# A recurrence of thirty steps: operations on 256 columns at once, and a loop body of four passes

## The edit

Sum, silu, square and scaling of a slot now each work on all 256 columns. The centring matrix and the weights stand side by side in one tile of 256 columns, so each half of silu's result is loaded once and multiplied by both. The semaphore of the centred halves is gone: the squares wait for the semaphore of the joint products. The first two passes are written out, and the loop runs seven times over four passes.

```diff
+AHEAD = 2
+BODY = 4
-        f_w = sb("f_w", [P, P])
+        f_cw = sb("f_cw", [P, 2 * P])
-        def centred(k):
-
-            return ps[:, k, 0:P]
+        def products(g):
+
+            return ps[:, (2, 3, 6, 7)[g], :].rearrange("p (k m w) -> p k m w", k=2, m=2)
+
+        def centred(g):
+
+            return products(g)[:, :, 0, :].rearrange("p k (h d) -> p k h d", h=HALVES)
 
         def mapped(g):
-            return ps[:, (2, 3, 6, 7)[g], 0:GC]
+
+            return products(g)[:, :, 1, :].rearrange("p k (h d) -> p k h d", h=HALVES)
...
+            def product(s, t, k):
+                pe.wait_ge(f_gate_ready, s + 1)
+                return mm(products(t)[:, k, :, :].rearrange("p m w -> p (m w)"), half_group(f_gate, t, k), f_cw[:, :])
+
             def slot(s, t, ending=False):
                 if not ending:
-
-                    for k in range(2):
-                        pe.wait_ge(f_gate_ready, s * 2 + k + 1)
-                        mm(centred(k), half_group(f_gate, t, k), C("center")).then_inc(f_centred, 1)
+                    product(s, t, 0)
                 if runs(s, 2, ending, t):
...
                         last = nc.tensor.transpose(state_ps(g)[:, k * P:(k + 1) * P], half_group(f_tok, g, k), C("ident"))
                     last.then_inc(f_turned, 1)
                 if not ending:
-                    for k in range(2):
-                        last = mm(mapped(t)[:, k * P:(k + 1) * P], half_group(f_gate, t, k), f_w[:, :])
-                    last.then_inc(f_mapped, 1)
-
-            for t in range(NG):
-                slot(t, t)
-            with pe.Fori(1, ITERS) as i:
-                for t in range(NG):
-                    slot(i * NG + t, t)
+                    product(s, t, 1).then_inc(f_mapped, 1)
+
+            for s in range(AHEAD * NG):
+                slot(s, s % NG)
+            with pe.Fori(0, (ITERS - AHEAD) // BODY) as i:
+                for r in range(BODY * NG):
+                    slot(i * (BODY * NG) + (AHEAD * NG + r), r % NG)
...
                     g = (t - 1) % NG
-                    for k in range(2):
-                        act.wait_ge(f_centred, s * 2 + k - 1)
-                        A_(f_squares[:, 4 * g + 2 * k:4 * g + 2 * k + 2, 0:D], centred(k).rearrange("p (h d) -> p h d", h=HALVES),
-                           ACT.Square).then_inc(f_squared, 1)
+                    act.wait_ge(f_mapped, s)
+                    A_(f_squares[:, 4 * g:4 * g + 4, 0:D].rearrange("p (k h) d -> p k h d", k=2), centred(g),
+                       ACT.Square).then_inc(f_squared, 1)
                 if not ending:
-                    for k in range(2):
-                        act.wait_ge(f_mid_ready, s * 2 + k + 1)
-                        A_(half_group(f_gate, t, k), half_group(f_mid, t, k), ACT.Silu, scale=1.0 / NORM_GAIN).then_inc(f_gate_ready, 1)
+                    act.wait_ge(f_mid_ready, s + 1)
+                    A_(group(f_gate, t), group(f_mid, t), ACT.Silu, scale=1.0 / NORM_GAIN).then_inc(f_gate_ready, 1)
...
                     dve.wait_ge(f_tanh_ready, s + 1)
-                    for k in range(2):
-                        STT(half_group(f_mid, t, k), state_ps(t)[:, k * P:(k + 1) * P], f_c_gain[:, 0:1], half_group(f_tanh, t, k),
-                            ALU.add, ALU.add).then_inc(f_mid_ready, 1)
+                    STT(group(f_mid, t), state_ps(t), f_c_gain[:, 0:1], group(f_tanh, t), ALU.add, ALU.add).then_inc(f_mid_ready, 1)
```

More of the change, by code:

```diff
@@ L333, in build @@
         f_rstd = sem("f_rstd")
-        f_centred = sem("f_centred")
         f_mapped = sem("f_mapped")
@@ L542, in _, with power @@
             pool.wait_ge(pool_order, 2)
[L544 to L547, removed]
+            def power(s, g):
+                pool.wait_ge(f_summed, s + 1)
+                nc.gpsimd.tensor_tensor(f_rstd_sb[:, g, :], f_sumsq[:, g, :], minus_half[:, :], ALU.pow).then_inc(f_rstd, 1)
+            for s in range(AHEAD * NG):
+                power(s, s % NG)
+            with pool.Fori(0, (ITERS - AHEAD) // BODY) as i:
+                for r in range(BODY * NG):
+                    power(i * (BODY * NG) + (AHEAD * NG + r), r % NG)
             nc.gpsimd.memset(euler[:, :], math.e).then_inc(euler_set, 1)
@@ L1135, in slot @@
                     g = (t - 1) % NG
-                    for k in range(2):
-                        act.wait_ge(f_centred, s * 2 + k - 1)
-                        A_(f_squares[:, 4 * g + 2 * k:4 * g + 2 * k + 2, 0:D], centred(k).rearrange("p (h d) -> p h d", h=HALVES),
-                           ACT.Square).then_inc(f_squared, 1)
+                    act.wait_ge(f_mapped, s)
+                    A_(f_squares[:, 4 * g:4 * g + 4, 0:D].rearrange("p (k h) d -> p k h d", k=2), centred(g),
+                       ACT.Square).then_inc(f_squared, 1)
                 if not ending:
-                    for k in range(2):
-                        act.wait_ge(f_mid_ready, s * 2 + k + 1)
-                        A_(half_group(f_gate, t, k), half_group(f_mid, t, k), ACT.Silu, scale=1.0 / NORM_GAIN).then_inc(f_gate_ready, 1)
[L1145 to L1149, removed]
+                    act.wait_ge(f_mid_ready, s + 1)
+                    A_(group(f_gate, t), group(f_mid, t), ACT.Silu, scale=1.0 / NORM_GAIN).then_inc(f_gate_ready, 1)
+            for s in range(AHEAD * NG):
+                slot(s, s % NG)
+            with act.Fori(0, (ITERS - AHEAD) // BODY) as i:
+                for r in range(BODY * NG):
+                    slot(i * (BODY * NG) + (AHEAD * NG + r), r % NG)
             slot(ITERS * NG, 0, True)
@@ L1348, in _ @@
             dve.wait_ge(late_weights_in, 16)
-            order.did(TS(f_w[:, :], bank(4)[:, 0:P], NORM_GAIN * D ** 0.5, None, ALU.mult, ALU.bypass))
+            order.did(V.tensor_copy(f_cw[:, 0:P], C("center")))
+            order.did(TS(f_cw[:, P:2 * P], bank(4)[:, 0:P], NORM_GAIN * D ** 0.5, None, ALU.mult, ALU.bypass))
             order.did(TT(f_c[:, :], bank(4)[:, P:P + 1], W("ffn_b"), ALU.add))
@@ L1474, in slot @@
                     dve.wait_ge(f_tanh_ready, s + 1)
-                    for k in range(2):
-                        STT(half_group(f_mid, t, k), state_ps(t)[:, k * P:(k + 1) * P], f_c_gain[:, 0:1], half_group(f_tanh, t, k),
-                            ALU.add, ALU.add).then_inc(f_mid_ready, 1)
+                    STT(group(f_mid, t), state_ps(t), f_c_gain[:, 0:1], group(f_tanh, t), ALU.add, ALU.add).then_inc(f_mid_ready, 1)
                 if runs(s, 1, ending, t):
                     g = (t - 1) % NG
-                    dve.wait_ge(f_squared, s * 2)
+                    dve.wait_ge(f_squared, s)
                     V.tensor_reduce(f_sumsq[:, g, :], f_squares[:, 4 * g:4 * g + 4, :], AX.X, ALU.add).then_inc(f_summed, 1)
@@ L1486, in slot @@
                     TT(group(f_tok, g).rearrange("p (j h d) -> p j h d", j=2, h=HALVES),
-                       mapped(g).rearrange("p (j h d) -> p j h d", j=2, h=HALVES),
+                       mapped(g),
                        f_rstd_sb[:, g, :].rearrange("p (j h) -> p j h", j=2).unsqueeze(3).broadcast_to([P, 2, HALVES, D]), ALU.mult).then_inc(f_scaled, 1)
[L1490 to L1494, removed]
+            for s in range(AHEAD * NG):
+                slot(s, s % NG)
+            with dve.Fori(0, (ITERS - AHEAD) // BODY) as i:
+                for r in range(BODY * NG):
+                    slot(i * (BODY * NG) + (AHEAD * NG + r), r % NG)
             for t in range(2):
```

## The computation

```python
def step(h, _):
    h = h + 0.01 * jnp.tanh(h)
    h = h * jax.nn.sigmoid(h)
    h = _layernorm(h, ln_w, ln_b)
    h = jnp.einsum('bsc,dc->bsd', h, W) + b
    return (h, None)
x, _ = jax.lax.scan(step, x, None, length=30)
```

## The kernel as it stood

| | before |
|---|---|
| median of 3 runs | 514.59 us (514.35 to 517.07) |
| profiled execution, its own time | 515.66 us |
| span of its profile | 513.5 us |
| PE busy | 454.7 us (89%) |
| DVE busy | 332.7 us (65%) |
| ACT busy | 335.4 us (65%) |
| POOL busy | 154.2 us (30%) |
| granted TensorE clock, mean | 0.99 |

### One profiled run, no edit

One profiled execution on the slowest core, in us unless ns is written; L12 is line 12 of the kernel. 1 busy time (PEld: TensorE's weight loads), 2 busy tenths in 40 slices (PEclk: granted clock), 3 DMA queues, 4 the chain that ended last, 5 costly groups with the idle time before them and its releaser, 6 DMA issues.

```text
span 513.5 us, 10006 instructions
## 1 busy us (share of the span) xinstructions
PE 454.7 (89%) x3064; PEld 287.0 (56%) x3064; DVE 332.7 (65%) x886; ACT 335.4 (65%) x883; POOL 154.2 (30%) x160
## 2 busy tenths in 40 slices
PE   2689988888898889887899999999999988789996
PEld 1533325453352442532788888888888854455323
DVE  2266734372462652734789989998998957956664
ACT  1024763557548656566899999999999966116662
POOL 4700300200000000000477777777777732002000
PEclk9999999998999999989999999999999999989999
DMA  6358200000000000000000000000000000000641
GB/s 258 107 190 271 61 2 0 1 0 19 16 12 6 16 18 16 0 0 0 1 0 0 0 0 0 0 0 0 0 0 0 0 1 2 3 1 0 142 110 41
DMA packets 13393, 16.59 MB, mean 32 GB/s; under 512 B 3168, under 2 KB 12192, under 8 KB 13120
## 3 DMA queue, kind: packets, MB, share of 16 engines
q1 hardware_dynamic: 12720, 15.00, 10.0%
q10 hardware_dynamic: 144, 1.22, 0.6%
q0 software_dynamic: 512, 0.13, 0.2%
HBM read 15.70 MB, written 0.66 MB: 32 GB/s over the span
## 4 chain that ended last, share of the span: by engine, by line
issue 46%; POOL 22%; PE 22%; DVE 4%; ACT 3%; DMA 2%; POOLq 1%; ACTq 0%
PE ps L565 22%; POOL f_rstd_sb L547 18%; POOL ids L529 3%; DMA ids<-id_table,idx 1%; DVE act_h L1227 1%; ACT squares L1035 1%; POOL wide L539 1%; DMA idx<-token_idx 1%; ACT logs L1040 1%; DVE space L1233 1%; DVE space L1227 1%; POOLq L546 1%; POOLq L544 0%; DVE space L1230 0%; DVE norm_tmp L1233 0%
## 5 line engine op out<-in xcount | busy, mean ns | idle before, releaser
L547 POOL TENSOR_TENSOR f_rstd_sb<-f_sumsq,minus_half 128x4 f32<-128x4 f32 x120 | 120.8, 1007 | 201.7 <-DVE f_sumsq L1481 201.7
L565 PE MATMUL ps<-ct,space 128*128 128x128 f32 x496 | 91.6, 308 | 4.2 <-ACT space L1143 1.6
L1233 DVE SCALAR_TENSOR_TENSOR space<-ps,f_c_gain,space 128x128 f32<-128x128 f32 x240 | 73.2, 347 | 18.0 <-ACT space L1133 10.9
L565 PEld LDWEIGHTS ps<-ct,space 128*128 128x128 f32 x496 | 68.6, 188 | 17.2 <-ACT space L1143 10.3
L565 PE MATMUL ps<-f_w,space 128*128 128x128 f32 x480 | 73.2, 275 | 0.0
L1143 ACT ACTIVATE space<-space 128x128 f32<-128x128 f32 x240 | 68.2, 310 | 2.7 <-DVE space L1233 0.4
L565 PEld LDWEIGHTS ps<-f_w,space 128*128 128x128 f32 x480 | 63.0, 192 | 0.0
L1138 ACT ACTIVATE f_squares<-ps 128x128 f32<-128x128 f32 x240 | 61.6, 278 | 0.3 <-PE ps L565 0.3
L1133 ACT ACTIVATE space<-ps,f_c 128x256 f32<-128x256 f32 x120 | 55.5, 462 | 3.8 <-PE ps L565 1.2
L799 PE MATMUL ps<-ct,space 128*128 128x128 f32 x240 | 52.0, 298 | 1.2 <-DVE space L1227 1.2
L1227 DVE TENSOR_TENSOR space<-ps,f_rstd_sb 128x256 f32<-128x256 f32 x120 | 49.8, 415 | 0.8 <-POOL f_rstd_sb L547 0.8
(11 more groups left out here) (241 smaller groups left out, 665.0 us busy)
## 6 DMA issues: line engine op xcount, KB each, us to landing
space<-id_dram SPq DMA_DIRECT2D x5, 768.0 KB, 6.0
wide<-share_dram SPq DMA_DIRECT2D x12, 256.0 KB, 6.7
wide<-id_dram SPq DMA_DIRECT2D x3, 768.0 KB, 10.9
ct<-consts ACTq DMA_DIRECT2D x1, 1192.0 KB, 5.7
wt<-weights SPq DMA_DIRECT2D x1, 1150.0 KB, 8.4
la<-layer_a SPq DMA_DIRECT2D x4, 225.5 KB, 2.5
lb<-layer_b SPq DMA_DIRECT2D x4, 194.5 KB, 2.4
space<-id_dram SPq DMA_DIRECT2D x3, 256.0 KB, 4.3
```

What stands on the lines that cost most here:

```text
L547: nc.gpsimd.tensor_tensor(f_rstd_sb[:, g, :], f_sumsq[:, g, :], minus_half[:, :], ALU.pow).then_inc(f_rstd, 1)
L565: return nc.tensor.matmul(o, l, r, start=start, stop=stop, **kw)
L1233: return V.scalar_tensor_tensor(out=o, in0=a, scalar=s, in1=b, op0=op0, op1=op1)
```

## Expected

The recurrence was taken as the bound, through a serial ring of 2.14 us a slot: 120 slots at 0.75 us more each add 90 us, so 514.6 becomes about 603 us, 8 times in 10 between 585 and 625.

## Timing with the edit

Run time went up by 17.0%.

| | before | after |
|---|---|---|
| profiled execution, its own time | 515.66 us | 601.87 us |
| span of its profile | 513.5 us | 600.0 us |
| executions near the full clock | 514.35 to 520.77 us | 600.44 and 601.87 us |
| executions at a mean granted clock of 0.72 to 0.73 | none | 738.76 and 741.48 us |
| PE busy | 454.7 us (89%) | 450.6 us (75%) |

The changed kernel is slower: near the full clock 1.170 times the time before, with an interval from 1.1645 to 1.1754. That ratio is of the two executions of after near the full clock; the other two ran at a lower granted clock and took 738.76 and 741.48 us, and the median of all four, 670.32 us, is the time of none of them. The lower clock is taken up with the experiments.

A forecast was written before the change was run, and what follows sets the result against it.

The forecast's parts named there:

- ScalarE's own work set the slot before: Recurrence before the change: ScalarE issues back to back, 1.35 us between silu pairs, plus 0.2 us where the loop turns.
- wide operations would make it less: ScalarE: four operations of 128 columns become two of 256, each costing less than two of 128.
- a wide square: ScalarE: a square on 256 columns, some 0.38 us, from 278 ns at 128 columns and 595 ns at 512.
- a wide silu: ScalarE, on the ring: silu on 256 columns 0.42 us, from 310 ns at 128 plus the slope of square.
- ScalarE's queue, forecast at about 1.17 us: Recurrence: the slot would fall to about 1.17 us if ScalarE stayed the bound.
- the late signal closes a ring: Recurrence: squares wait for the second joint product, next silu for the squares, its products for that silu; 2.14 us a slot.
- Its length: The ring per slot: 0.42, 0.05, 1.3, 0.05 and 0.32 us, summing to 2.14 us.
- 0.05 to TensorE: On the ring, from silu's end on ScalarE to TensorE: 0.05 us, as before the change.
- 1.3 for product, transposes and product: TensorE, on the ring: product, two transposes, product, taken as 1.3 us where the same columns took 1.46 before.
- 0.05 to ScalarE: On the ring, the signal from TensorE's second joint product to ScalarE: 0.05 us.
- 0.32 until silu can issue: ScalarE, on the ring: from the square until the next silu can issue, 0.32 us.
- 22 loop turns fewer would fall into slack: Recurrence loop: turns, now 7 and not 29, fall into slack; 0.2 us each would be saved only if ScalarE's queue bounded.

## Review

### Why the time came out as it did, and where the prediction was right or wrong

The main cause is one wait. After the change the squares of a slot on ScalarE stand behind the semaphore of both joint products, the next silu stands behind the squares in ScalarE's queue, and the next products need that silu. Squares to silu 0.28 us, silu to TensorE 0.46, products with the transposes between them until the squares start 1.39: 2.13 us a slot by the timeline, 2.134 over the stage, against 1.399 before. With centring apart and the squares waiting for that alone, all else wide, the kernel took 526.35 us instead of 600.44 and 601.87, and the slot 1.50 us; with the same four matmuls and the squares waiting for the last of them it took 740.69 us, at a mean clock of 0.725. With the joint products kept and only the two transposes moved behind them, it took 579.77 us and the slot 1.908. The recurrence's 120 powers on GpSimd span 253.9 us after and 166.5 us before, and the difference, 87.4 us, is that of the kernels (86.5 us of span). Narrow matmuls aren't what makes the early signal cheap: with four matmuls of 128 columns and the late signal, the first slots, at the full clock and without transposes, are 1.94 us apart, and those of the changed kernel 1.91.

That ScalarE can't go around the wait is seen in the trace: it is idle for 1.08 us in front of the squares of each slot, though the sum that the next silu needs was done 0.57 us before. The Trainium skill, page "Perfetto Trace Analysis", section "Tensor Engine Instruction (MATMUL, LD_WEIGHTS)", says of the engines' queues that ScalarE and VectorE take theirs strictly in order. This trace agrees, by those 0.57 us.

Point by point:
- That ScalarE's own work set the slot before, and that wide operations would make it less: right. I gave a wide square 0.38 us and a wide silu 0.42; they took 0.383 and 0.408. ScalarE's queue, forecast at about 1.17 us, is 1.05: the slot of 2.13 less the wait of 1.08. In no kernel here did that queue set the slot: even with the squares waiting for centring alone, the ring of 1.49 us did.
- That the late signal closes a ring which is longer than any engine's queue: right, and shown by the two kernels that shorten it.
- Its length: I added 0.42 for silu, 0.05 to TensorE, 1.3 for product, transposes and product, 0.05 to ScalarE and 0.32 until silu can issue, 2.14 us. Measured were 0.41 and 0.05, 1.39 for the products with the way to ScalarE (I had 1.35), and 0.28, 2.13 us. That the sum is off by only 0.01 us is in part luck: two misses of 0.04 us cancel, and the 1.3 us was taken from a stretch of 1.46 us without a working of the difference. The forecast was 603 us, and the executions at the full clock took 600.44 and 601.87.
- That 22 loop turns fewer would fall into slack: right. With the gaps filled to keep the clock up, a loop of one pass took 605.60 us and a loop of four 604.29. The price of a turn, 0.2 us, stands in none of the rows that I gave for it; the trace of the kernel before has it, 1.55 us from one slot's silu pair to the next (323.33 to 324.88) where the others are 1.35.
- That TensorE's clock stays as it was: I took it for granted and never said it, and it failed. Half of the changed kernel's executions took 738.76 and 741.48 us at a mean granted clock of 0.72 to 0.73, far outside the 585 to 625 us forecast. The step that is missing in the prediction is which of its two levels the clock takes in a ring where TensorE waits for 0.78 us of each slot. A version with a loop of one pass had such a mean clock in all four executions (740.00 to 743.20 us), and its trace shows the granted clock fall from 1.00 to 0.50, the level of 1.2 GHz, at the start of the recurrence and stay there, with a slot of 3.28 us; the same kernel with six bf16 matmuls of 256 columns in each gap, on another chip, lost the clock at the same place, had it back by 255 us and took 605.60 us. So the ring costs twice: 87 us by its own length, and in some executions 140 us more as at the low clock its TensorE piece takes 2.54 us instead of 1.39. That the changed kernel's own 740 us executions went that way is an inference from their equal time and mean clock; no trace of them exists.

The Trainium skill, page "TensorE: Matmul & The Clock Gate", section "What's actually happening", describes the half-rate clock as the default that activity on TensorE releases. These runs agree where the clock came back: in the 5 us in which it rose, PE was recorded busy for 5.00 us with the gaps filled and for 4.89 with the early signal. With the gaps open and a loop of one pass PE was busy for 152.51 of 200 us, and the clock stayed at 0.50.

What stays open: why two of four executions of the changed kernel kept the full clock when eight of eight of two close relatives (a loop of one pass, and matmuls of 128 columns with the late signal) didn't. The idle time in front of the recurrence doesn't tell: PE was busy for 2.30 of 5 us there in the changed kernel, at 1.00 all through. Nor is it settled whether the ring's gaps can start the fall. In four traces (a loop of one pass, with and without filling, a loop of four with it, and the early signal) the clock was down at the first products, but with matmuls of 128 columns and the late signal it fell in the third slot, behind two gaps of 0.78 us. And the filled kernels ran on another chip than the one with the loop of one pass and no filling. On both chips the clock was seen to fall, but that it would have stayed low on the second one with the gaps open isn't shown.

### What to carry to other kernels

Fusing two products that share an operand also fuses their signals: before doing it, ask which consumer needed the first one alone and what stands behind that consumer in its engine's queue. Busy time says nothing about such a change; add up each closed path of waits from one slot to the next and compare the longest with the fullest queue. And when a change puts a gap into every slot of a matmul stage, look at the granted clock of several executions: one profile at the full clock isn't evidence that the kernel keeps it. A gap can be made smaller: with the transposes moved behind the products TensorE waited for 0.56 us a slot instead of 0.78, and all four executions stayed between 577.02 and 583.45 us. Or it can be filled: with six matmuls a slot, which add no time to the ring, all eight executions took 601.62 to 609.92 us, where kernels without them, on another chip, took up to 743.20.

### What the runs showed of the hardware

The same ring has two steady paces, 2.13 and 3.28 us a slot. At the full clock PE was recorded busy for 19.11 of 30 us in the changed kernel, and the clock stayed at 1.00 for the whole stage; in the kernel with the loop of one pass PE was recorded busy for 152.51 of 200 us, a larger share, and the clock stayed at 0.50 for the whole stage. With the gaps open, which of the two it is was settled in these traces within the first three slots. Only kernels with fuller slots came back from the low clock: in the window of 5 us in which it rose PE was recorded busy for 4.89 us with the early signal and for 5.00 us with the gaps filled, where the kernel with the loop of one had 3.44 us in its first window at 0.50.
